# The end of a query projection in a two-layer transformer kernel: moved diagonals, an earlier square, and two score tiles in its tail

## What was changed

The eight diagonals of the key scales are multiplied on GpSimd behind its last weights, no longer on VectorE between the last four heads. For the last query unit ScalarE squares the tile first and rounds its high half after it, and VectorE adds the square to the sum before it forms the low half. TensorE computes the score tiles of head 0 for the first two query tiles in the projection's block: one ahead of the sums of squares, in place of six filler products, and one behind them, followed by three fillers in place of six. The sums go to another bank. ScalarE ends the projection with an exponential of one column, which makes the table of that function load there. The attention then computes only the third and fourth score tile of head 0 at its start.

```diff
--- before.py
+++ after.py
@@ -1188,6 +1188,14 @@
             QSEG = ((0, TOK, V_NQ),)
 
 
+            def score_matmuls(pe, h, t):
+                b = t // 2
+                for i, (l, r) in enumerate(PASSES):
+                    last = pe.matmul(bank[t % 2][:], QS_[:, l, bass.ds(h, 1), t * P:(t + 1) * P],
+                                     KS[:, r, bass.ds(h, 1), b * SK:(b + 1) * SK],
+                                     start=(i == 0), stop=(i == 2))
+                last.then_inc(sem("b_sfull"), 1)
+
             with ExitStack() as pr:
                 t_ = tensors(pr, "l1proj")
                 WS = t_("WS", [P, 2, 2, 2, KT, 2 * HD], F16)
@@ -1195,6 +1203,7 @@
 
                 dg = ln_x[:].rearrange("p t (k n) -> p (t k) n", k=KT)
                 ms = t_("ms", [P, NB * KC + TT])
+                first_exp = t_("first_exp", [P, 1])
                 rT = t_("rT", [P, KT, EG])
                 KB, SQB = bank[0:4], bank[4:6]
                 UNITS = NB * H
@@ -1278,6 +1287,10 @@
                                 router_weights()
                             if p == HP // 2 + 1:
                                 inverse_rms(0, 0, NB * KC)
+                        pool.wait_ge(sem("p_rr"), 1)
+                        for c in range(NB * KC):
+                            pool.tensor_tensor(dg[:, c, :], ident[:], rr[:, c:c + 1].to_broadcast([P, P]), ALU.mult)\
+                                .then_inc(sem("p_dg"), 1)
                         inverse_rms(1, NB * KC, NB * KC + TT)
 
                     @block.tensor
@@ -1333,23 +1346,33 @@
                             pe.wait_ge(sem("p_dg"), c + 1)
                             pe.matmul(bank[6 + c // KC][:, (c % KC) * P:(c % KC + 1) * P], ones[:],
                                       dg[:, c, :], start=True, stop=True).then_inc(sem("p_rK"), 1)
-                        pe.wait_ge(sem("p_low"), UNITS + H - 3)
-                        keep_busy(pe, 6, bank[0])
+                        pe.wait_ge(sem("p_low"), UNITS + H - 2)
+                        score_matmuls(pe, 0, 0)
                         pe.wait_ge(sem("p_ssq"), UNITS + H)
-                        sums(bank[4], NB * KC, NB * KC + TT)
-                        keep_busy(pe, 6, bank[3])
+                        pe.wait_ge(sem("p_low"), UNITS + H - 1)
+                        sums(bank[2], NB * KC, NB * KC + TT)
+                        score_matmuls(pe, 0, 1)
+                        keep_busy(pe, 3, bank[5])
 
                     @block.scalar
                     def _(act):
-                        def rows(n, h, segs, dst):
-
-                            act.wait_ge(sem("p_kmm"), n + 1)
-                            for c0, w, v in segs:
-                                act.activation(dst(0, c0, w), KB[n % 4][:, c0:c0 + w], ACT.Copy,
-                                               scale=vec[:, v, h:h + 1])
+                        def square(n):
                             if n >= 2:
                                 act.wait_ge(sem("p_ssq"), n - 1)
                             act.activation(SQB[n % 2][:], KB[n % 4][:], ACT.Square).then_inc(sem("p_sq"), 1)
+
+                        def rows(n, h, segs, dst):
+
+                            act.wait_ge(sem("p_kmm"), n + 1)
+                            if n == UNITS + H - 1:
+                                square(n)
+                            for c0, w, v in segs:
+                                last = act.activation(dst(0, c0, w), KB[n % 4][:, c0:c0 + w], ACT.Copy,
+                                                      scale=vec[:, v, h:h + 1])
+                            if n == UNITS + H - 1:
+                                last.then_inc(sem("p_qlast"), 1)
+                            else:
+                                square(n)
 
                         def query_weights(p):
                             slot, turn = (p % 2) * 2, HP // 2 + p // 2 + 1
@@ -1373,6 +1396,7 @@
                         act.wait_ge(sem("p_rK"), NB * KC)
                         for b in range(NB):
                             act.activation(rK[:, b, :], bank[6 + b][:], ACT.Copy)
+                        act.activation(first_exp[:], ones[:, 0:1], ACT.Exp)
 
                     @block.vector
                     def _(dve):
@@ -1431,16 +1455,16 @@
                                 square_sum(n, b, h == 0)
                                 norm_part(n)
                         for h in range(H):
+                            if h == H - 1:
+                                dve.wait_ge(sem("p_sq"), UNITS + H)
+                                square_sum(UNITS + h, NB, False)
+                                dve.wait_ge(sem("p_qlast"), 1)
                             rest(UNITS + h, h, QSEG, lambda s, c0, w: QS_[:, s, h, c0:c0 + w])
-                            square_sum(UNITS + h, NB, h == 0)
+                            if h < H - 1:
+                                square_sum(UNITS + h, NB, h == 0)
                             if h == H // 2:
                                 mean_squares(0, bank[6], 0, NB * KC)
-                            if h >= H - 4:
-                                dve.wait_ge(sem("p_rr"), 1)
-                                for c in (2 * (h - H + 4), 2 * (h - H + 4) + 1):
-                                    dve.tensor_scalar(dg[:, c, :], ident[:], rr[:, c:c + 1], None, ALU.mult)\
-                                       .then_inc(sem("p_dg"), 1)
-                        mean_squares(1, bank[4], NB * KC, NB * KC + TT)
+                        mean_squares(1, bank[2], NB * KC, NB * KC + TT)
                         dve.wait_ge(sem("p_rr"), 2)
                         qr = rr[:, NB * KC:NB * KC + TT]
                         dve.tensor_scalar(rq[:], qr, SCALE1, None, ALU.mult)
@@ -1549,12 +1573,7 @@
                         def scores(h, t):
                             n = 4 * h + t
                             pe.wait_ge(sem("b_max"), 2 * n + 2)
-                            b = t // 2
-                            for i, (l, r) in enumerate(PASSES):
-                                last = pe.matmul(SB[t % 2][:], QS_[:, l, bass.ds(h, 1), t * P:(t + 1) * P],
-                                                 KS[:, r, bass.ds(h, 1), b * SK:(b + 1) * SK],
-                                                 start=(i == 0), stop=(i == 2))
-                            last.then_inc(sem("b_sfull"), 1)
+                            score_matmuls(pe, h, t)
 
                         def attend(h, t, par):
                             b = t // 2
@@ -1598,7 +1617,8 @@
 
                         pe.wait_ge(sem("in_ob"), 32)
                         for t in range(TT):
-                            scores(0, t)
+                            if t >= 2:
+                                scores(0, t)
                             values(0, 0, t // 2, t % 2)
                             if t < 2:
                                 pe.matmul(ACC[t][:], ones[0:1, :], obr[:], start=True, stop=False,
```

## What the kernel has to compute

```python
def rms_norm(x, scale, eps=1e-6):
    ms = jnp.mean(jnp.square(x), axis=-1, keepdims=True)
    return x * jax.lax.rsqrt(ms + eps) * scale

def sdpa(q, k, v):
    scores = jnp.einsum('bshd,blhd->bhsl', q, k) / jnp.sqrt(D)
    return jnp.einsum('bhsl,blhd->bshd', jax.nn.softmax(scores, axis=-1), v)

img_ctx, txt_ctx = context[:, :257], context[:, 257:]
q = rms_norm(x @ q_w + q_b, nq_s).reshape(B, S, H, D)
out = sdpa(q, rms_norm(txt_ctx @ k_w + k_b, nkt_s), txt_ctx @ v_w + v_b) \
    + sdpa(q, rms_norm(img_ctx @ ki_w + ki_b, nki_s), img_ctx @ vi_w + vi_b)   # heads split off
return out.reshape(B, S, H * D) @ o_w + o_b
```

## Where the time went without the edit

| | |
|---|---|
| median of 3 runs | 632.98 us (632.62 to 636.86) |
| profiled execution | 633.83 us, span 632.0 us |
| granted TensorE clock, mean | 0.986 of full speed |
| TensorE busy | 578.5 us (92% of the span) |
| VectorE busy | 446.3 us (71%) |
| ScalarE busy | 401.0 us (63%) |
| GpSimd busy | 370.2 us (59%) |

### One profiled run, no edit

The page is one execution under the profiler, slowest core; times in us unless marked ns, Lnnn a source line. Parts: engine busy times, 40 slices in busy tenths (PEclk is TensorE's granted clock), DMA queues, the critical chain, the costliest instruction groups (busy, mean ns, idle before and its releaser), DMA issues. The chain is left out here.

```text
span 632.0 us, 15747 instructions
## 1 busy us (share of the span) xinstructions
PE 578.5 (92%) x5343; PEld 396.9 (63%) x5343; DVE 446.3 (71%) x1111; ACT 401.0 (63%) x981; POOL 370.2 (59%) x477
## 2 busy tenths in 40 slices
PE   4779999989998998999988999999996789999996
PEld 2436566657554577884456888888885546555654
DVE  5777878776899528999749989999997363333332
ACT  2458878874343427899748887887876244555552
POOL 1578888962388938968714423333333157777773
PEclk9989999999999999999999999999999899999999
DMA  8156767764000004424206785555656895000000
GB/s 244 50 117 148 172 148 137 165 103 118 1 0 1 1 1 149 136 85 123 78 18 104 122 128 116 119 114 116 133 116 102 240 330 192 0 0 0 0 1 34
DMA packets 132895, 62.57 MB, mean 99 GB/s; under 512 B 103570, under 2 KB 128916, under 8 KB 132852
## 3 DMA queue, kind: packets, MB, share of 16 engines
q1 hardware_dynamic: 132852, 62.01, 43.1%
HBM read 35.78 MB, written 0.52 MB: 57 GB/s over the span
## 5 line engine op out<-in xcount | busy, mean ns | idle before, releaser
L1629 ACT ACTIVATE l1head_X<-l1head_X,l1head_nm,l_rq 128x257 f32<-128x257 f32 (+1 forms) x128 | 75.2, 590 | 18.1 <-POOL l1head_nm L1505 18.1
L1505 POOL TENSOR_TENSOR l1head_nm<-l1head_mx,l_nrq 128x2 f32<-128x2 f32 x64 | 16.0, 250 | 105.4 <-DVE l1head_mx L1691 105.4
L1883 PE MATMUL bank<-all_xT,moe_WG 128*128 128x512 f16 x336 | 77.1, 379 | 0.4 <-POOL moe_WD L1834 0.3
L2032 DVE TENSOR_TENSOR moe_su<-bank,moe_si 128x512 f32<-128x512 f32 x28 | 19.3, 691 | 69.4 <-ACT moe_si L1946 69.4
L1568 PE MATMUL bank<-l1head_PT,l1head_V 128*128 128x128 f16 x768 | 54.7, 223 | 7.3 <-DMA l1head_PT<-all_ln_x 7.1
L1029 DVE CUSTOM_DVE_ANT_0 l0head_X<-bank,l_mask 128x512 f32<-128x512 f32 x64 | 44.0, 687 | 22.5 <-PE bank L674 22.1
L1883 PEld LDWEIGHTS bank<-all_xT,moe_WG 128*128 128x128 f16 x336 | 32.6, 98 | 34.7 <-DVE moe_su L2032 1.1
L1554 PE MATMUL bank<-all_wide,l_QS_ 128*128 (+1 forms) x192 | 51.9, 379 | 0.7 <-DVEq L1745 0.7
L1691 DVE CUSTOM_DVE_ANT_0 l1head_X<-bank,l_rK 128x257 f32<-128x257 f32 (+1 forms) x128 | 48.6, 417 | 5.4 <-PE bank L1554 5.4
L1568 PEld LDWEIGHTS bank<-l1head_PT,l1head_V 128*128 128x128 f16 x768 | 46.9, 100 | 8.3 <-DMA l1head_PT<-all_ln_x 7.8
L1831 POOL TENSOR_TENSOR moe_WG<-all_wide,moe_WG 128x256 f16<-128x256 f32 x56 | 36.3, 669 | 27.0 <-ACT moe_WG L1932 25.5
(11 more groups left out here) (234 smaller groups left out, 1539.7 us busy)
## 6 DMA issues: line engine op xcount, KB each, us to landing
all_scales<-in_ffn_scales SPq DMA_DIRECT2D x8, 384.0 KB, 3.6
all_wide<-in_L_ffn_w_gate SPq DMA_DIRECT2D x8, 352.0 KB, 6.9
all_wide<-in_L_ffn_w_up SPq DMA_DIRECT2D x8, 352.0 KB, 6.8
all_ahead<-in_w_o_rows SPq DMA_DIRECT2D x4, 512.0 KB, 4.1
all_ahead<-in_L_xattn_k_w SPq DMA_DIRECT2D x8, 256.0 KB, 3.1
all_ahead<-in_L_xattn_ki_w SPq DMA_DIRECT2D x8, 256.0 KB, 3.7
all_ahead<-in_L_xattn_v_w SPq DMA_DIRECT2D x8, 256.0 KB, 3.2
all_ahead<-in_L_xattn_q_w SPq DMA_DIRECT2D x8, 256.0 KB, 3.0
```

Of the source, the lines that this page charges most:

```text
L1629: act.activation(X[:, t, c0:c0 + w], X[:, t, c0:c0 + w], ACT.Exp, bias=nm[:, t, s:s + 1], scale=rq[:, t:t + 1], accum_out=den[:, t, s:s + ...
L1883: last = pe.matmul(out[:], WG[:, u % 4, l, m, k, :], xT[:, r, k, :], start=(n == 0), stop=(n == 5))
```

## A guess before measuring

The prediction took a chain of single steps between second projection and second attention as the bound, with no engine full. Third tile about 4.0 us and first exponential 3.2 us earlier gave a gain of 3.2 to 4.0: 629.2 us, range 628.2 to 631.4.

## On the chip

Change in run time: -0.76%.

The changed kernel takes 627.75 us (median of 14 runs, 623.79 to 632.01) against 632.8 us (14 runs, 629.91 to 636.86): ratio 0.9924, 95% interval 0.9903 to 0.9946. That is 4.8 us less, by the interval 3.4 to 6.1 us. The profiled execution took 629.71 us, its span is 627.9 us.

The account below looks back on a forecast made before the run.

Parts of the forecast that it names:

- What bounds the seam, and the diagonals on GpSimd: Between second projection and second attention: a chain of single steps bounds; eight diagonals take about 3.4 us, sums end 2.4 us earlier.
- The start of the next block: Attention's start after the projection's last scalings: mean, power and scalings follow as before, so it comes 2.4 us earlier.
- The two tiles already done: Attention's start: with two score tiles of 0.82 us done, TensorE needs about 3.6 us to the third, before 5.27.
- The third tile and the first exponential: Attention's start: third score tile about 4.0 us earlier, first exponential 3.2 us earlier with its table already loaded.
- The slower way: Diagonals on GpSimd at 1.16 us each end at 322.8, delaying sums; third tile 1.9 us later, 634.9 us; no own chance.
- The time: Whole kernel: 629.2 us, range 628.2 to 631.4, from a gain of 3.2 to 4.0 us; within 1% at chance 0.96.
- behind it nothing new waits: Attention after the third tile and first exponential: no new waiting, so the sum is a gain of 3.2 to 4.0 us.

## Afterwards

### Why the prediction was right on the seam and wrong on the time

The main cause of the gain is the shorter seam between projection and attention. From the last query unit's products to the third score tile the kernel before takes 15.03 us with TensorE at full clock, and the changed kernel 11.16 us, the same in two traces: 3.87 us less. The two parts that carry it were shown apart in the traces. With the diagonals on GpSimd and without the early tiles the stretch is 13.03 us; with only the early square and the early table load it is 15.02 us. So the diagonals are worth 1.99 us, the two early tiles with fewer fillers 1.87 us, and the square and the table load nothing by themselves; whether the diagonals would give as much without the early square was not run. In the times only part of this shows. With the seam made 3.47 us longer again by 16 fillers, the changed kernel ran at 0.9970 of the kernel before (0.9945 to 0.9995) in place of 0.9924, and with the diagonals back on VectorE at 0.9959 (0.9934 to 0.9985). Without the early tiles it ran at 0.9947 and 0.9913, not clearly slower than with them (0.9924 and 0.9936), so their 1.87 us stands in the traces alone.

- *What bounds the seam, and the diagonals on GpSimd* (right in kind). The prediction said that eight diagonals take 3.4 us there, 0.43 each, and no longer hold up the sums. They took 2.90 us, 0.36 each, so the sums of squares ended 3.04 us earlier against the last query products, where 2.4 was forecast. About half of the surplus is the cheaper diagonals; the other half is that the prediction added up the durations of TensorE's rows, and these overlap: a score tile's row lasts 0.81 us, but the next product starts 0.64 us after it. The Trainium skill, in "GPSIMD Engine Reference", Key points, says that GpSimd shares its SBUF interfaces with VectorE, with contention for VectorE's instructions in a 2-port perf mode or with two SBUF inputs. Little is seen of it here: beside the diagonals VectorE's low half took 0.75 us, and 0.73 to 0.75 in the kernel before; but it reads its tile from a PSUM bank and only the high half from SBUF, so this is no test of two such inputs.
- *The start of the next block* (the lag was wrong). The prediction kept the old lag. Before, TensorE's first product began 0.45 us after VectorE's last scaling ended; in the changed kernel it began 0.92 us after it, waiting for VectorE's first instruction of the block. This took back 0.47 us, most of what the sums gave beyond the forecast.
- *The two tiles already done* (mis-sized). The prediction took 2 x 0.82 us off the 5.27 us from the attention's first product to the third tile, which leaves 3.6. It took 3.97 us, 1.30 less than before, as each tile held TensorE for only 0.65 us until the next product.
- *The third tile and the first exponential* (close, the tile by luck). Forecast were 4.0 and 3.2 us earlier; measured 3.87 and 3.34 us. The 3.87 is 3.04 from the sums, less 0.47 of lag, plus 1.30 from the tiles: three misses of 0.6, 0.5 and 0.3 us that nearly cancel.
- *The slower way* (did not happen). Diagonals at 1.16 us each would have delayed the sums; they took 0.36.
- *The time* (wrong). 629.2 us with a range of 628.2 to 631.4 was forecast, and 627.75 was measured. The step that failed is the last one: "behind it nothing new waits", so the seam's 3.2 to 4.0 us, read from a single trace, were taken as the whole sum, and anything else was put at nothing. The runs showed more in its place. The ratio of 0.9924 means 4.8 us less (3.4 to 6.1), a repeat 0.9936, 4.05 us (2.3 to 5.7). Both intervals hold 3.87, so the excess of 0.2 to 0.9 us is not clear of noise here, and its cause stays open. The range was too narrow for this noise as well: its base was the median of three runs that themselves lay between 632.62 and 636.86.

The runs showed a term that the forecast could have held. In the kernel before, TensorE stands idle twice for 0.94 us between the last diagonals' products (timeline; then windows: window, length, busy time of PE, its weight loads, DVE, ACT and POOL, granted clock, share of the DMA engines, GB/s):

```profile
316.97 0.71 PE L1334 MATMUL bank<-all_ln_x,l_ones 128*128 128x128 f32 x4 [0.94 <-DVE all_ln_x L1441]
...
318.62 0.71 PE L1334 MATMUL bank<-all_ln_x,l_ones 128*128 128x128 f32 x4 [0.94 <-DVE all_ln_x L1441]
```

```profile
317.00:319.00 2.00, 1.06 (x7) 0.87 (x8) 1.76 (x5) 0.00 (x0) 0.00 (x0) 1.00 0.00 0
319.00:321.00 2.00, 2.00 (x15) 1.37 (x14) 0.00 (x0) 1.09 (x2) 0.00 (x0) 1.00 0.00 0
```

In this trace the granted clock stayed at 1.00; in a second trace of the same kernel it fell to 0.50 behind these pauses, six fillers took 2.65 us in place of 1.46, and the seam took 16.69 us, 1.66 more. The changed kernel with its diagonals put back on VectorE showed the same fall, and a seam of 16.05 us where 12.8 was expected. That makes two of the five traces of kernels with the pauses; none of six traces of kernels without them shows it. The timed executions point the same way: a mean granted clock under 0.980 stands in 7 of 102 executions of kernels with the pauses, and in none of 59 of kernels without them. This sign is coarse, as the mean is over the whole execution, and that with the seam of 16.69 us has one of 0.989. The Trainium skill, in "TensorE: Matmul & The Clock Gate", What's actually happening, says that the gate follows how busy the array has been; the traces agree in that within this seam the fall stands only behind the pauses, and show that the same pauses don't always bring it. Against an execution with the fall the change gains 16.69 - 11.16 = 5.53 us. Averaged over the five traces the fall would be worth 0.7 us (an estimate, two fifths of 1.66).

What stays open is how much of the measured time this is. The kernel without the early tiles, whose seam is 2.0 us shorter at full clock, ran 3.4 us (1.8 to 5.0) and 5.5 us (3.5 to 7.5) faster than the kernel before: the 2.7 us of seam and fall fit the first and fall short of the second. The kernel before with fillers in the pauses kept its clock in its trace and was no faster (1.0014, 0.9989 to 1.0039); 0.7 us less would be 0.9989, the very edge of that interval. So the clock as the cause of the excess is neither shown nor ruled out. The other candidate, that the early tiles also shorten the attention, is not borne out by time: with two tiles close together the stretch from the third tile to the first product behind the attention (the router of the mixture of experts) was 176.00 to 176.97 us in five traces, and without 176.04 to 179.20 in six; but two tiles put together without a shorter seam left the time at 1.0003 (0.9981 to 1.0025). From trace to trace that stretch goes with TensorE's wait for the transfers that transpose the probabilities, 3.7 us at 176.00 and 7.7 us at 179.20.

### What to carry to other kernels

At a seam, where every engine waits for a chain of short steps, move what one busy engine does in front of the last common step to an engine that is already done, and fill the waiting with work of the next stage in place of fillers: here that was 1.99 and 1.87 us of the seam. Add up such a chain from the starts of the rows and not from their durations: a score tile of 0.81 us held TensorE for 0.65. Measure such a gain between two marks in the traces, not by spans: unchanged code ahead of the change put the first mark anywhere between 310.51 and 316.09 us. Short pauses of TensorE that look free in one trace may cost the clock in the next execution, so a forecast should carry that as a term, and its range the spread of single runs.

### What the hardware showed that was not expected

Two executions of one kernel, with the same pauses of 0.93 to 0.94 us, had a granted clock of 1.00 and of 0.50 behind them. And in the changed kernel TensorE's first product of the new block came 0.92 us after VectorE's last instruction of the old one, 0.45 us before; SyncE's first transfer came 0.26 us after it in both. The other traces tell which parts bring this. From SyncE's first transfer to TensorE's first product it was 0.19 to 0.20 us in the five traces with the diagonals on VectorE and without early tiles (one of them has the early table load), 0.28 us in one with the diagonals on VectorE and early tiles, 0.57 us in two with the diagonals on GpSimd and no early tiles, and 0.66 us in three with both moved. So most of the longer lag came with the diagonals' move, and the 1.99 us is what is left after it; why VectorE's first instruction comes later there was not tried.
